# Last attention: each query and key row projected once, f16 halves spread into interleaved rows by on-chip transfers, batch loops unrolled

## What was changed

The query and key weights are laid out once. The projection yields 64 rows of queries for every group of four key heads in place of 128, ScalarE and VectorE write high and low halves to `q_parts` and `k_parts`, and SyncE spreads them by transfers within the chip's SBUF into alternate rows of `q_hi`, `q_lo` and `k_split`: four transfers of 64 rows by 1 KB for each half of the queries, two of 64 rows by 256 B for each half of the keys. The first scores of a batch wait for the high queries and the keys, the transposed scores also for the low queries. The loops over batches are unrolled on TensorE, ScalarE, VectorE and GpSimd.

```diff
 def l3_queries_laid_out(chip, pool, raw):
     for k in range(KT):
-        for c in range(2):
-            src = raw[:, k, 256 * c:256 * c + 256].rearrange("p (r i d) -> p i r d", r=4, i=4)
-            dst = wq[:, k, 512 * c:512 * c + 512].rearrange("p (i r h d) -> p i r h d", i=4, r=4, h=2)
-            for half in range(2):
-                nc.gpsimd.tensor_scalar(dst[:, :, :, half], src, lnw[:, k:k + 1], None, ALU.mult)
+        src = raw[:, k, :].rearrange("p (g i d) -> p i g d", g=KV3, i=HEADS3 // KV3)
+        dst = wq[:, k, :].rearrange("p (i g d) -> p i g d", g=KV3, i=HEADS3 // KV3)
+        nc.gpsimd.tensor_scalar(dst, src, lnw[:, k:k + 1], None, ALU.mult)
...
+            @block.sync
+            def _(sp):
+                def spread(b):
+                    s = b % 2
+                    sp.wait_ge(s_qhi, b + 1)
+                    for c in range(NC):
+                        for h in range(2):
+                            sp.dma_start(qhi[h:P:2, s, c * QG * P:(c + 1) * QG * P], qsrc[64 * c:64 * c + 64, s, 0, :])\
+                              .then_inc(s_spk[s], 16)
+                    for h in range(2):
+                        sp.wait_ge((s_khi, s_klo)[h], b + 1)
+                        for c in range(NC):
+                            sp.dma_start(k4[h:P:2, s, c * P:(c + 1) * P], ksrc[64 * c:64 * c + 64, s, h, :])\
+                              .then_inc(s_spk[s], 16)
+                    sp.wait_ge(s_qlo, b + 1)
+                    for c in range(NC):
+                        for h in range(2):
+                            sp.dma_start(qlo[h:P:2, s, c * QG * P:(c + 1) * QG * P], qsrc[64 * c:64 * c + 64, s, 1, :])\
+                              .then_inc(s_spl[s], 16)
+                for b in range(NB):
+                    spread(b)
...
                     for u in tiles:
                         for k in range(KT):
-                            mm = nc.tensor.matmul(pa[:, u // QG, (u % QG) * P:(u % QG + 1) * P],
-                                                  wq[:, k, u * P:(u + 1) * P], hb(b)(k),
+                            mm = nc.tensor.matmul(pa[:, 0, u * P:(u + 1) * P], wq[:, k, u * P:(u + 1) * P], hb(b)(k),
                                                   start=(k == 0), stop=(k == KT - 1))
...
                 def keys(b):
-                    for c in range(NC):
-                        for k in range(KT):
-                            mm = nc.tensor.matmul(pk[:, c * P:(c + 1) * P], wk[:, k, c * P:(c + 1) * P], cb(b)(k),
-                                                  start=(k == 0), stop=(k == KT - 1))
+                    for k in range(KT):
+                        mm = nc.tensor.matmul(pk, wk[:, k, :], cb(b)(k), start=(k == 0), stop=(k == KT - 1))
...
                     if unit == 0:
-                        after(pe, s_qlo, b + 1)
-                        after(pe, s_k4, b + 2)
+                        pe.wait_ge(s_qlo, b + 1)
+                        pe.wait_ge(s_spk[s], 128 * (b // 2 + 1))
...
                     if pair == 0:
                         after(pe, s_nmb, b + 1)
+                        pe.wait_ge(s_spl[s], 64 * (b // 2 + 1))
...
                     if not last:
-                        queries(n, range(0, 4))
+                        queries(n, range(0, 2))
                     weights_transposed(b, 0, first=not before)
                     scores_t(b, s, 1)
                     if not last:
-                        queries(n, range(4, 8))
+                        queries(n, range(2, 4))
...
-                with pe.Fori(0, NB // 2 - 1) as pair:
-                    for u in range(2):
-                        step(pair * 2 + (u + 1), 1 - u)
+                for b in range(1, NB - 1):
+                    step(b, b % 2)
...
                 def front(b, s):
                     after(dve, s_qhi, b + 1)
-                    nc.vector.tensor_tensor(qlo[:, s, :], pa[:, :, :].rearrange("p a n -> p (a n)"), qhi[:, s, :],
-                                            ALU.subtract).then_inc(s_qlo, 1)
+                    nc.vector.tensor_tensor(qsrc[:, s, 1, :], pa[:, 0, :], qsrc[:, s, 0, :], ALU.subtract)\
+                      .then_inc(s_qlo, 1)
                     after(dve, s_khi, b + 1)
-                    nc.vector.scalar_tensor_tensor(out=k4[:, s, :], in0=khi[:], scalar=lowk[:, 0:1], in1=pk,
-                                                   op0=ALU.mult, op1=ALU.add).then_inc(s_k4, 1)
+                    nc.vector.tensor_tensor(ksrc[:, s, 1, :], pk, ksrc[:, s, 0, :], ALU.subtract).then_inc(s_klo, 1)
```

More of the change, by code:

```diff
@@ L2151, in l3_attention_weights @@
     r = chip.regA
-    q, k, v = KT * HEADS3 * 2 * HD3, KT * KV3 * 2 * HD3, KT * KV3 * HD3
+    q, k, v = KT * HEADS3 * HD3, KT * KV3 * HD3, KT * KV3 * HD3
     o1, o2, o3 = q + k, q + k + KT * D, q + k + KT * D + v
@@ L2164, in l3_attention_loads @@
     own = lambda g: a["l3_wo"][64 * (g % 2):64 * (g % 2) + 64, g // 2, :].rearrange("(i d) o -> d i o", d=HD3)
-    keys = a["l3_wk"].rearrange("p k (g c) -> p (k g) c", g=KV3)[:, :, 0:2 * HD3]
+    keys = a["l3_wk"].rearrange("p k (g c) -> p (k g) c", g=KV3)[:, :, 0:HD3]
     return [(raw_queries, a["l3_wq"], landed),
@@ L2282, in l3_attention @@
         head4 = sb("head4", [P, QG])
-        lowk = sb("low_k", [P, 2])
         ones32 = sb("ones32", [P, 2, 32])
@@ L2287, in l3_attention @@
         qlo = sb("q_lo", [P, 2, NQ * P], F16)
-        khi = sb("k_hi", [P, NC * P], F16)
+        qsrc = sb("q_parts", [P, 2, 2, QG * P], F16)
+        ksrc = sb("k_parts", [P, 2, 2, P], F16)
         k4 = sb("k_split", [P, 2, NC * P], F16)
@@ L2311, in l3_attention @@
         s_khi = sem("k_hi_ready")
-        s_k4 = sem("k_split_ready")
+        s_klo = sem("k_lo_ready")
+        s_spk = [sem(f"q_hi_and_k_spread_{s}") for s in range(2)]
+        s_spl = [sem(f"q_lo_spread_{s}") for s in range(2)]
         s_v = sem("v_ready")
@@ L2337, in l3_attention @@
         pm, py = ps("mix", [P, D]), ps("y", [P, D])
-        pk, pv_, pn = pm[:, 0:2 * P], pm[:, 2 * P:3 * P], pm[:, 3 * P:4 * P]
+        pk, pv_, pn = pm[:, 0:P], pm[:, 2 * P:3 * P], pm[:, 3 * P:4 * P]
         with nc.Block() as block:
+            @block.sync
[19 more added lines that the diff above has]
+                    spread(b)
             @block.gpsimd
@@ L2342, in _ @@
                 rounded.constants(pool)
-                with pool.Fori(0, NB) as b:
+                for b in range(NB):
                     rounded.rstd(pool, b, b)
@@ L2348, in _ @@
                 pe.wait_ge(s_c, 5)
-                pe.wait_ge(s_k, 5)
+                pe.wait_ge(s_k, 4)
                 pe.sem_inc(s_pv, 1)
@@ L2357, in queries @@
                         for k in range(KT):
-                            mm = nc.tensor.matmul(pa[:, u // QG, (u % QG) * P:(u % QG + 1) * P],
-                                                  wq[:, k, u * P:(u + 1) * P], hb(b)(k),
+                            mm = nc.tensor.matmul(pa[:, 0, u * P:(u + 1) * P], wq[:, k, u * P:(u + 1) * P], hb(b)(k),
                                                   start=(k == 0), stop=(k == KT - 1))
-                    if tiles[-1] == NQ - 1:
+                    if tiles[-1] == QG - 1:
                         mm.then_inc(s_qp, 1)
                 def keys(b):
-                    for c in range(NC):
-                        for k in range(KT):
-                            mm = nc.tensor.matmul(pk[:, c * P:(c + 1) * P], wk[:, k, c * P:(c + 1) * P], cb(b)(k),
-                                                  start=(k == 0), stop=(k == KT - 1))
+                    for k in range(KT):
+                        mm = nc.tensor.matmul(pk, wk[:, k, :], cb(b)(k), start=(k == 0), stop=(k == KT - 1))
                     mm.then_inc(s_kp, 1)
@@ L2500, in step @@
                     weighted_values(b, s, 1)
-                queries(0, range(0, 8))
+                queries(0, range(0, 4))
                 keys(0)
@@ L2525, in queries, with keys @@
                     after(act, s_qp, b + 1)
-                    nc.scalar.copy(qhi[:, s, :], pa[:, :, :].rearrange("p a n -> p (a n)")).then_inc(s_qhi, 1)
-                def keys(b):
+                    if b >= 2:
+                        act.wait_ge(s_spk[s], 128 * (b // 2))
+                        act.wait_ge(s_spl[s], 64 * (b // 2))
+                    nc.scalar.copy(qsrc[:, s, 0, :], pa[:, 0, :]).then_inc(s_qhi, 1)
+                def keys(b, s):
                     after(act, s_kp, b + 1)
-                    after(act, s_k4, b + 1)
-                    nc.scalar.copy(khi[:], pk).then_inc(s_khi, 1)
+                    nc.scalar.copy(ksrc[:, s, 0, :], pk).then_inc(s_khi, 1)
                 def exponentials(b, n):
@@ L2569, in step @@
                     if not last:
-                        keys(b + 1)
+                        keys(b + 1, 1 - s)
                     weights_stored(b, 2)
@@ L2580, in _ @@
                 queries(0, 0)
[L2581 to L2585, removed]
+                keys(0, 0)
```

(12 more changed lines are left out.)

## What the kernel has to compute

```python
x = _rmsnorm(hidden_states, ln_w)
q = jnp.einsum('bqd,hd->bqh', x, wq).reshape(B, Qlen, N_HEADS, HEAD_DIM)
k = jnp.einsum('bkd,hd->bkh', encoder_hidden_states, wk).reshape(B, Klen, N_KV_HEADS, HEAD_DIM)
v = jnp.einsum('bkd,hd->bkh', encoder_hidden_states, wv).reshape(B, Klen, N_KV_HEADS, HEAD_DIM)
...
k = jnp.repeat(k, N_REP, axis=1)
v = jnp.repeat(v, N_REP, axis=1)
scores = jnp.einsum('bhqd,bhkd->bhqk', q, k) / np.sqrt(HEAD_DIM).astype(np.float32)
attn = jax.nn.softmax(scores.astype(jnp.float32), axis=-1).astype(q.dtype)
out = jnp.einsum('bhqk,bhkd->bhqd', attn, v)
out = out.transpose(0, 2, 1, 3).reshape(B, Qlen, HIDDEN)
return jnp.einsum('bqh,dh->bqd', out, wo)
```

## Where the time went without the edit

| what | value |
|---|---|
| median of three runs | 1630.79 us |
| the profiled execution's own time (its span) | 1635.9 us |
| TensorE matmul busy | 1409.3 us (86%) |
| VectorE busy | 1042.4 us (64%) |
| ScalarE busy | 338.8 us (21%) |
| GpSimd busy | 69.3 us (4%) |
| query and key projection, matmuls of 128x128 f32 (queries alone) | 63.9 us, 512 records |
| first projection of the stage: queries, then keys | 9.01 us (64 records), 1.84 us (15 records) |
| GpSimd's last laying out of query weights, until / first VectorE work of the norm after it | 1242.30 / 1243.12 |
| VectorE's last work before the norm ends | 1241.03 |
| the last attention's projection and scores | 1259.5 to about 1475 us of the span |

### Profiler output for the unedited kernel

One profiled execution on the slowest core, in us unless ns is written; L12 is line 12 of the kernel. 1 busy time (PEld: TensorE's weight loads), 2 busy tenths in 40 slices (PEclk: granted clock), 3 DMA queues, 4 the chain that ended last, 5 costly groups with the idle time before them and its releaser, 6 DMA issues. The chain is left out here.

```text
span 1635.9 us, 25134 instructions
## 1 busy us (share of the span) xinstructions
PE 1409.3 (86%) x8501; PEld 811.8 (50%) x8501; DVE 1042.4 (64%) x1603; ACT 338.8 (21%) x666; POOL 69.3 (4%) x105
## 2 busy tenths in 40 slices
PE   2999957999999996798999999999686799996665
PEld 1666723444444445444666665565344565652232
DVE  6577559787784126422577777777654356677886
ACT  1333322211213103100211111111101232331221
POOL 2000003000000000000000000000014000000000
PEclk9799858999999997899999999999898899998787
DMA  5000001110100206400000000000400000000000
GB/s 214 2 0 0 1 23 36 39 39 19 38 14 1 84 0 99 94 0 6 23 18 22 27 27 21 27 21 18 115 11 1 1 1 0 0 0 0 13 19 19
DMA packets 54100, 44.81 MB, mean 27 GB/s; under 512 B 38752, under 2 KB 38944, under 8 KB 53280
## 3 DMA queue, kind: packets, MB, share of 16 engines
q1 hardware_dynamic: 54048, 44.11, 9.6%
HBM read 42.00 MB, written 2.10 MB: 27 GB/s over the span
## 5 line engine op out<-in xcount | busy, mean ns | idle before, releaser
L1008 DVE TENSOR_SCALAR f_side<-f_chunk 128x1536 f16<-128x1536 f32 x165 | 148.7, 957 | 44.1 <-PE f_sum L843 42.9
L843 PE MATMUL f_sum<-f_side,f_diag 128*128 128x512 f16 x495 | 121.4, 385 | 8.7 <-POOL f_diag L777 5.8
L1708 PEld LDWEIGHTS a_ps_b<-h_all,weights_a 128*128 128x128 f32 x768 | 90.4, 196 | 14.4 <-issue 12.5
L1708 PE MATMUL a_ps_b<-h_all,weights_a 128*128 (+1 forms) x768 | 93.2, 282 | 2.0 <-POOL a_ones L1664 2.0
L1788 PE MATMUL a_ps_y<-weights_a,a_o_t 128*128 128x512 f32 x192 | 89.2, 604 | 2.3 <-DVE a_v L1898 1.4
L843 PEld LDWEIGHTS f_sum<-f_side,f_diag 128*128 128x128 f16 x495 | 47.4, 99 | 87.8 <-issue 46.6
L862 PE MATMUL f_gate<-h_all,f_w_t 128*128 128x512 f32 (+1 forms) x176 | 86.8, 593 | 0.0
L862 PE MATMUL f_up<-h_all,f_w_t 128*128 128x512 f32 (+1 forms) x176 | 79.6, 593 | 0.0
L919 PE MATMUL f_sum<-weights_a 128*128 128x512 f32 (+1 forms) x176 | 75.7, 592 | 0.0
L492 PE MATMUL a_o<-weights_a 128*128 128x128 f32 x512 | 74.6, 300 | 0.0
L492 PEld LDWEIGHTS a_o<-weights_a 128*128 128x128 f32 x512 | 67.1, 208 | 8.1 <-issue 4.5
(11 more groups left out here) (337 smaller groups left out, 2485.9 us busy)
## 6 DMA issues: line engine op xcount, KB each, us to landing
f_chunk<-in_l_w SPq DMA_DIRECT2D x30, 256.0 KB, 3.0
weights_a<-in_l_wgu SPq DMA_DIRECT2D x16, 232.0 KB
weights_a<-in_l_wq SPq DMA_DIRECT2D x48, 64.0 KB, 2.4
weights_a<-in_l_wo SPq DMA_DIRECT2D x16, 192.0 KB, 9.0
weights_a<-in_l_wd SPq DMA_DIRECT2D x16, 192.0 KB, 3.1
x_res<-in_x SPq DMA_DIRECT2D x1, 2048.0 KB, 8.0
ctx_nat<-in_ctx SPq DMA_DIRECT2D x1, 2048.0 KB, 11.2
a_mask<-in_mask SPq DMA_DIRECT2D x1, 2048.0 KB, 15.6
```

The source lines that it names most:

```text
L843: mm = nc.tensor.matmul(psum[:, j, :], diag[:, k, :], side[:, k % RING, j * D:(j + 1) * D], start=(k == 0), stop=(k == LEVELS - 1), skip_g ...
L1008: nc.vector.tensor_scalar(side[:, k % RING, :], wch[:, u, :], bounds[k], steps[k][0], ALU.is_le if k < ZERO else ALU.is_gt, ALU.mult).then ...
L1708: mm = nc.tensor.matmul(pb[:, u % 2, g * P:(g + 1) * P], wq_of(k, u, g), h_t[:, k, bass.ds(b * P, P)], start=(k == 0), stop=(k == KT - 1))
```

## Measured

Change in run time: +0.66%.

The changed kernel takes 1643.33 us (median of four runs, 1641.53 to 1643.85), the kernel before 1633.42 us beside it: a ratio of 1.0066, 95% interval 1.0044 to 1.0087. It is slower by about 10 us, and outside the predicted range of 1612 to 1641 us.

A forecast was written before the change was run, and what follows sets the result against it. TensorE was taken to set steps 0 and 1, VectorE's chain steps 3 to 6. Minus 8, 2.5, 1.3 and 1, plus 5.5, gave minus 7 to minus 5 us beside a possible few more: 1625 us, range 1612 to 1641.

The forecast's parts named there:

- TensorE loses 4.85 us of work a batch, 39 us in all: Last attention: half of two 3.84 us query groups and half of a 2.01 us key group removed per batch, over eight batches.
- Steps 0 and 1 gain 8 us in all, because TensorE sets them, and step 2 gains 1 us: Steps 0 and 1, without rounding, each gain 4.85 us and give back about 0.9 to the transfer; step 2: minus 1.
- In steps 3 to 6 VectorE's chain is the cycle, plus 2.0 us for the transfer, 1.35 us longer a step: Late steps: VectorE's front saves 0.65 us, the transfer adds 2.0; plus 1.35 us each, plus 5.5 us together.
- the way to the other side: Twelve queued transfers land after 4 us, idle TensorE gets less clock: plus 3 us in seven steps, 1645 us; slower given 0.21.
- The first scores of the stage come 2.5 us earlier: Stage start: queries and keys of 9.01 and 1.84 us halve, less the transfer, before the first scores: minus 2.5 us.
- GpSimd's relaying halves and the stage starts 1.3 us earlier: Before the norm: GpSimd's relaying of the weights, the last work there, halves, so the stage starts 1.3 us earlier.
- Beside the sum, a possible few us more: A possible few us more, set beside the sum of minus 7 to minus 5 us and not fixed in size.

## Afterwards

### Why the prediction was wrong

The forecast was 1625 us, 8 us faster than the 1633 us of the kernel before; the measured time was 1643.3 us, 10 us slower and outside the range of 1612 to 1641 us. Steps are counted here from one batch's spreading of its row maxima by VectorE to the next batch's, seven in all, numbered from 0; the scores of a batch come in four groups, of which the first has to wait for its keys and high queries. The main cause of the measured outcome is the transfer of the split keys into interleaved rows, which stands between VectorE's split of the keys and the first scores of each batch. TensorE is idle for 4.2 to 4.8 us a step until that transfer lands, and the granted clock falls behind that idle time: in a late step it is 1.00 ahead of the wait and 0.60 behind it, and the stretch from the first scores to the second takes 5.70 us instead of 3.27. With 16 useless matmuls put into the idle time, and every transfer left as it was, the kernel took 1630.8 us, 12.6 us less than the changed one, and the stretch 3.27 us again. With the keys alone put back to double projection and a split in place, it took 1613.7 us, 29.6 us less.

- **TensorE loses 4.85 us of work a batch, 39 us in all.** Nearly right for the work removed: in a late step the two query groups fell from 3.84 to 2.05 us each and the key group from 2.01 to 1.12 us, 4.5 us together. TensorE's whole matmul time fell by 27 us only (1409.3 to 1382.4 us), as other matmuls of the stage took longer: the weighted values rose from 20.4 to 24.5 us, the value projection from 10.8 to 16.6 us. And the work was removed just ahead of the point where TensorE waits, and became idle time there.
- **Steps 0 and 1 gain 8 us in all, because TensorE sets them, and step 2 gains 1 us.** This step of the prediction failed, and it is the largest miss: 9 us of gain were forecast, and the three took 2.35, 0.19 and 0.94 us longer, 3.5 us together. The sum had one landing of 2.3 us behind the keys. In these steps the first scores wait for eight transfers that SyncE issues one after another at 0.6 us each, 4.9 us in all, and the last lands 1.8 us after its own issue began: in step 0 it is 6.3 us from the first issue to the scores (1286.47 to 1292.76). With four of the eight issued by GpSimd the wait of steps 0 and 1 fell from 4.18 to 2.45 us and the kernel to 1636.1 us. Behind the wait the lowered clock adds its part: in step 0 the stretch from the first scores to the second took 5.09 us instead of 3.27, at a granted clock of 0.61.
- **In steps 3 to 6 VectorE's chain is the cycle, plus 2.0 us for the transfer, 1.35 us longer a step.** The mechanism and the term for the transfer held: the scores came 2.48 us behind the split keys instead of 0.39. A late step took 1.5 us longer than a full-clock one before, which is near the forecast by luck, as missing terms nearly cancel: the clock, plus 2.4 us a step; the way of VectorE to the low half of the queries, minus 1.9 us; the way from the second scores to the next spreading, minus 0.4 us. Over the four steps it is 3.0 us where 5.5 us were forecast, because two of them had a slow stretch before as well. The clock was named only as the way to the other side, at 1645 us, beside transfers that queue and land after 4 us; its 4 us of landing and its plus 3 us were the author's estimates, which no row gives. The runs show both halves of it with other numbers: the transfers did queue, at 0.6 us of issue each, but the landing took 1.8 us; TensorE was idle for 4.8 us in each of these steps and the clock did fall behind that, to 0.60 in the window of a late step, with 2.4 us lost in it.
- **The first scores of the stage come 2.5 us earlier.** Wrong for the same two reasons: the first query projection fell from 9.01 to 5.44 us (not to half, as the granted clock was 0.69 there and 0.81 before), and a wait of 6.12 us for the transfers followed. The first spreading came 1.85 us later, counted from the first projection.
- **GpSimd's relaying halves and the stage starts 1.3 us earlier.** Right for the norm: from the last update of x to its first work it is 2.48 us instead of 3.77. But from there to the first query projection it is 17.01 us instead of 16.38, so the stage starts only 0.7 us earlier by this; where the 0.6 us went is not shown.
- **Beside the sum, a possible few us more.** No run shows this term by itself; in its place the runs show the unrolling as a whole. It was taken too small, and that hid how large the loss is. The kernel before with nothing but the loops unrolled took 1623.1 us, 10 us less. Against that kernel the rest of the change costs 20 us: 12.6 us of it came back with the clock. Of the remaining 7.7 us the traces show 4.8 us over the seven steps and 1.8 us ahead of them, which are the wait for the transfers less what the change saves. 1 us is not accounted for, or 1.7 us if the 0.7 us of the earlier start are counted against it.

The late steps come out only 1.5 us longer than a full-clock one before (27.37 beside 25.84 us) because all this adds up: minus 1.9 us on VectorE between spreading and low half (13.79 to 11.90 us), minus 0.7 us for shorter splits, plus 2.1 us of transfer, plus 2.4 us of clock, minus 0.4 us between the second scores and the next spreading, which is plus 1.5. With nothing but the loops unrolled the first of these ways shortens as well, to 12.35 us.

What stays open: of the 10 us that unrolling gives, about 3 us are, by one trace of each, two slow stretches that the kernel before had in late steps and the unrolled one had not. The rest is shorter ways on both engines with 781 fewer instructions executed; that those instructions are the cause was argued, not isolated. Nothing was forecast for the part of the stage behind the seven steps; it took 1.6 us longer (30.19 beside 28.62 us), and unrolling alone already made it 1.3 us longer.

### What to carry to other kernels

Work taken off TensorE just ahead of a wait that VectorE's chain and a transfer end did not pay here: with 27 us less of it the kernel was 10 us slower, and behind the 4.82 us of idle time that took its place the granted clock was 0.60, so such a sum needs a line for the clock. The transfers between a producer and its consumer cost a landing plus every issue ahead of the last on the same engine, here 1.8 us plus up to seven times 0.6. When a change bundles a rewrite with unrolling, run the unrolling alone: here it was worth 10 us, and the rest lost 20. When it bundles two operands, price them apart: with the keys put back and the queries projected once, the kernel took 1613.7 us, 19 us less than the kernel before; its scores sum other rows than the reference, so this is the price of the work and not a finished kernel.

### What the runs showed of the hardware

- In the changed kernel the issue of one on-chip transfer took 0.6 us on SyncE for 64 rows, whether the row was 1 KB or 256 B (medians of 596 ns), and from the start of the issue to landing it took 1.8 us for the keys and 2.0 to 2.1 us for the queries (medians). With the high query transfers issued by GpSimd, an issue took 0.52 us there.
- Matmuls put into a wait paid for themselves: 3.79 us of useless work a step made the changed kernel 12.6 us faster (1643.3 to 1630.8 us).
- The clock did not follow the length of the last wait alone. With the high query transfers issued by GpSimd, a wait of 2.45 us left it full in step 0 (1.00 over the 3.28 us from the first scores to the second) and the same wait was followed by the lowered clock in step 1 (0.52 over 5.99 us). With the keys put back, waits of 1.06 us left it full in steps 0 to 2 (1.00 over 3.27 us in step 0) and behind waits of 1.87 us it was lowered in all four late steps (4.84 to 6.12 us, 0.50 over the longest). The kernel before had it lowered in two late steps (0.65 over 4.89 us) though TensorE was busy for 24.80 of 26 us there. What else enters wasn't isolated.
- Unrolled code of seven steps on four engines showed no cost in the steps: the unrolled kernel was faster in each of the seven but the first, which was equal (24.70 us in both). Behind them it was 1.3 us slower, at a lower granted clock (0.83 instead of 0.88).
